# First-edge comparisons moved beside layer 0, and deeper rings where layer 2 becomes node rows

### What is the reference?

```python
# x: 50000 x 256; src, dst, edge_type: 12500 edges, dst in ascending order
h = relu(layernorm(x))
for l in range(3):                                   # layer 0, 1, 2
    e = relu((h[dst] - h[src]) @ thetas[l].T + h[src] @ phis[l].T)
    agg = segment_max(e, src); agg = where(agg < -1e30, 0, agg)
    h = relu((agg - mean(agg)) * rsqrt(var(agg) + 1e-5) * gammas[l] + betas[l])
x = x + h
h = relu(layernorm(x))
m = clifford_linear(h[src] * rel[edge_type], msg_w, msg_b) * gate[edge_type] * norm(degrees)
x = x + clifford_linear(h + segment_sum(m, dst), upd_w, upd_b)
```

### What was edited?

Four things change. The comparisons of `first_in_group` leave `layers` and run in `rank_and_layer0`, two for each chunk and as the last piece of each step of VectorE; the destinations for a group of four tiles are loaded once for two chunks. In `last_rows` the ring of loads of x has 8 slots for 4 and is filled five chunks ahead for three, in the room of `m.same`; the PSUM banks of its products are three pairs for two. The turn of stores that an indirect addition waits for is kept by tile (`need` has 100 entries for 25) and awaited before each tile's addition and not once for each group.

```diff
--- before.py
+++ after.py
@@ -181,7 +181,7 @@
         m.gates = sb("gates", [P, TILES], F32)
         m.sums = sb("sums", [P, 2, 2, CHUNKS], F32)
         m.coef = sb("coef", [P, 3, 2], F32)
-        m.need = sb("need", [1, GROUPS], I32)
+        m.need = sb("need", [1, TILES], I32)
         m.first_dst = sb("first_dst", [P, TILES], I32)
         m.scale = sb("scale", [P, TILES], F32)
         m.src_info = m.meta[:, :, 0:4].bitcast(I32)
@@ -243,8 +243,8 @@
     dve_own, pool_own = sem("dve_own0"), sem("pool_own0")
     top_ready, top_ps, dst_out = sem("top_ready"), sem("top_ps"), sem("dst_out")
     top = m.big[0:TILES, 9500:9501]
-    tops = m.big[0:1, 9600:9600 + 4 * GROUPS].rearrange("p (w g) -> p w g", w=4)
-    topi = m.big[0:1, 9800:9800 + GROUPS].bitcast(I32)
+    tops = m.big[0:1, 9600:9600 + 4 * TILES].rearrange("p (w t) -> p w t", w=4)
+    topi = m.big[0:1, 10100:10100 + TILES].bitcast(I32)
     NEG = {(0, 3), (1, 2), (2, 3)}
     BLOCK = [[0, 1, 2, 3], [1, 0, 3, 2], [2, 3, 0, 1], [3, 2, 1, 0]]
 
@@ -328,7 +328,7 @@
                 v.scalar_tensor_tensor(m.gidx[:, w, :], idc[:, w, :], float(N), idc[:, w, :], ALU.is_lt, ALU.mult)
             v.tensor_copy(m.gidx[:, 2, :], idc[:, 2, :])
             v.wait_ge(top_ps, 1)
-            chain(v.tensor_reduce(tops[:, 0, :], ps[0:1, 7, 0:TILES].rearrange("p (g u) -> p g u", u=GT), mybir.AxisListType.X, ALU.max))
+            chain(v.tensor_copy(tops[:, 0, :], ps[0:1, 7, 0:TILES]))
             chain(v.tensor_copy(topi, tops[:, 0, :]))
             chain(v.tensor_scalar(topi, topi, 9, None, ALU.arith_shift_right))
             chain(v.tensor_copy(tops[:, 1, :], topi))
@@ -526,6 +526,12 @@
 
     junk = m.meta[:, :, :].rearrange("p t w -> p (t w)")[:, 0:3 * CW].bitcast(BF16).rearrange("p (n k) -> p n k", n=6)
     keys = sb("keys_of_chunk", [P, 2, CW], I32)
+    ends = sb("ends_r", [P, 2, GW], F32)
+    junk_e = sb("junk_e", [P, (GT + 1) * GT // 2 * P], BF16)
+    first_to = sb("first_to", [P, GW], BF16)
+    before = sb("before_r", [P, TILES], F32)
+    ends_in = [sem(f"ends_in{q}") for q in range(2)]
+    compared = Signal(sem("compared"), 3)
     occ = sb("occ", [P, 2], F32)
     looked = sb("looked", [P, 2], F32)
     rankf = sb("rankf", [P, 2], F32)
@@ -546,7 +552,14 @@
                 sp.dma_start(keys[:, q % 2, :], bass.AP(tensor=m.keys.tensor, offset=c * CW, ap=[[0, P], [1, CW]]))\
                   .then_inc(keys_in[q], 16)
 
-            staged(sp, CHUNKS, SLOTS, (0, load_keys))
+            def load_ends(c, q, turn):
+
+                if q % 2 == 0:
+                    sp.wait_ge(compared.sem, compared.free(c, 3))
+                    sp.dma_start(ends[:, q // 2, :], bass.AP(tensor=m.dst_row.tensor, offset=c * CW, ap=[[0, P], [1, GW]]))\
+                      .then_inc(ends_in[q // 2], 16)
+
+            staged(sp, CHUNKS, SLOTS, (0, load_keys), (0, load_ends))
 
         @block.gpsimd
         def _(g):
@@ -580,6 +593,9 @@
         def _(v):
             chain = Chain(v, dve_own)
             v.sem_inc(occ_done.sem, occ_done.ahead)
+            v.sem_inc(compared.sem, compared.ahead)
+            v.memset(first_to[:, 0:GW - P], 1.0)
+            chain(v.tensor_copy(first_to[:, GW - P:GW], m.earlier[:, 0, 0:P]))
             v.tensor_copy(run[:, :, :, :], m.base[:, :, :, :]).then_inc(run_ready, 1)
 
             def statistics(c, q, turn):
@@ -637,8 +653,23 @@
                 for u in range(2):
                     v.tensor_scalar(row[2 * q + u][:, C_E:C_E + D], ps[:, 2, u * D:u * D + D], 0.0, None, ALU.max).then_inc(row_ready, 1)
 
-            staged(v, CHUNKS, SLOTS, (0, finish), (1, count_equal), (2, statistics), (2, scales), (1, place_edges),
-                   chain=chain, counts=(0, 0, 1, 1, 0))
+            def first_in_group(c, q, turn):
+
+                v.wait_ge(ends_in[q // 2], (turn + 1) * 16)
+                v.wait_ge(compared.sem, compared.free(c, 2))
+                settle(v, m)
+                for u in (2 * (q % 2), 2 * (q % 2) + 1):
+                    t = c * 2 + u % 2
+                    to = u * (u + 1) // 2 * P
+                    last = v.scalar_tensor_tensor(junk_e[:, to:to + u * P + P], ends[:, q // 2, 0:u * P + P], m.numbers[:, bass.ds(t, 1), 1],
+                                                  first_to[:, GW - P - u * P:GW], ALU.is_equal, ALU.mult, accum_out=before[:, bass.ds(t, 1)])
+                last.then_inc(compared.sem, 1)
+
+            staged(v, CHUNKS, SLOTS, (0, finish), (1, count_equal), (2, statistics), (2, scales), (1, place_edges), (0, first_in_group),
+                   chain=chain, counts=(0, 0, 1, 1, 0, 0))
+            v.wait_ge(compared.sem, compared.done(CHUNKS - 1))
+            chain(v.tensor_scalar(before[:, :], before[:, :], 0.0, float(2 * N), ALU.is_gt, ALU.mult))
+            chain(v.tensor_tensor(m.first_dst[:, :], before[:, :], m.numbers[:, :, 1], ALU.add))
 
         @block.scalar
         def _(a):
@@ -927,13 +958,7 @@
     junk = sb("junk_l", [P, 2, 2, CW], BF16)
     t2 = sb("t2_l", [P, 8, 2], F32)
     by_layer = range(1, L)
-    keys = summed[:, :, :, :].rearrange("p q h e -> p q (h e)")
-    junk_k = maxima[:, :, :, :].rearrange("p q h e -> p (q h e)").bitcast(BF16)
-    first_to = junk[:, 0, :, :].rearrange("p h e -> p (h e)")
-    before = sb("before_l", [P, TILES], F32)
-    keys_in = [[sem(f"keys_in{l}_{q}") for q in range(2)] for l in by_layer]
     looked_up = sem("looked_up")
-    compared = [Signal(sem(f"compared{l}"), 3) for l in by_layer]
     crow = sb("crow", [P, 2, P], F32)
     c_out = sb("c_out", [P, D], F32)
     dve_own = sem("dve_own")
@@ -964,15 +989,7 @@
                     sp.dma_start(m.projected[bass.ds(c * CW, CW), :].rearrange("(u p) k -> p u k", p=P),
                                  own[:, q, :, :]).then_inc(stored[n][q], 16)
 
-                def load_keys(c, q, turn):
-
-                    if q % 2 == 0:
-                        ahead_of = (q + 2 * n) % GT
-                        sp.wait_ge(compared[n].sem, compared[n].free(c, 3))
-                        sp.dma_start(keys[:, q // 2, :], bass.AP(tensor=m.dst_row.tensor, offset=c * P + (n * CHUNKS - ahead_of) * P,
-                                                                 ap=[[0, P], [1, GW]])).then_inc(keys_in[n][q // 2], 16)
-
-                staged(sp, CHUNKS, SLOTS, (2, load_keys), (0, store))
+                staged(sp, CHUNKS, SLOTS, (0, store))
 
         @block.gpsimd
         def _(g):
@@ -1082,11 +1099,6 @@
                 v.sem_inc(rows_ready[n].sem, rows_ready[n].ahead)
                 v.sem_inc(scanned[n].sem, scanned[n].ahead)
                 v.sem_inc(sum_ready[n].sem, sum_ready[n].ahead)
-                v.sem_inc(compared[n].sem, compared[n].ahead)
-                if n > 0:
-                    v.wait_ge(squared[n - 1].sem, squared[n - 1].done(CHUNKS - 1))
-                v.memset(first_to[:, 0:GW - P], 1.0)
-                chain(v.tensor_copy(first_to[:, GW - P:GW], m.earlier[:, 0, 0:P]))
                 for h in range(2):
                     last = v.tensor_scalar(crow[:, h, :], m.ones[:, :], m.coef[:, 2, h:h + 1], None, ALU.mult)
                 last.then_inc(c_ready, 1)
@@ -1115,22 +1127,7 @@
                     v.tensor_tensor(summed[:, q % 2, :, :], ps[:, SLOTS + q, :].rearrange("p (h e) -> p h e", h=2), maxima[:, q % 2, :, :],
                                     ALU.add).then_inc(sum_ready[n].sem, 1)
 
-                def first_in_group(c, q, turn):
-
-                    k, u = q // 2, (q + 2 * n) % GT
-                    to = u * (u + 1) // 2 * P
-                    v.wait_ge(keys_in[n][k], (turn + 1) * 16)
-                    v.wait_ge(compared[n].sem, compared[n].free(c, 3))
-                    settle(v, m)
-                    v.scalar_tensor_tensor(junk_k[:, to:to + u * P + P], keys[:, k, 0:u * P + P], m.numbers[:, bass.ds(c + n * CHUNKS, 1), 1],
-                                           first_to[:, GW - P - u * P:GW], ALU.is_equal, ALU.mult,
-                                           accum_out=before[:, bass.ds(c + n * CHUNKS, 1)]).then_inc(compared[n].sem, 1)
-
-                staged(v, CHUNKS, SLOTS, (0, first_in_group), (0, copy_rows))
-                v.wait_ge(compared[n].sem, compared[n].done(CHUNKS - 1))
-                if n == L - 2:
-                    chain(v.tensor_scalar(before[:, :], before[:, :], 0.0, float(2 * N), ALU.is_gt, ALU.mult))
-                    v.tensor_tensor(m.first_dst[:, :], before[:, :], m.numbers[:, :, 1], ALU.add)
+                staged(v, CHUNKS, SLOTS, (0, copy_rows))
                 chain(v.memset(maxima[:, 1, :, :], 0.0))
                 staged(v, CHUNKS, SLOTS, (0, scan), (0, add_own))
                 v.wait_ge(squared[n].sem, squared[n].done(CHUNKS - 1))
@@ -1148,7 +1145,9 @@
     sem = lambda n: m.sem(f"{n}_x")
     LD = 4
     XS = 4
-    xrow = sb("xrow", [P, LD, 2, D], F32)
+    XL = 8
+    PS = 3
```

(37 more changed lines are left out.)

### What did one profiled run look like?

How to read it: one execution, slowest core, us unless ns; L and a number is a source line. 1 busy time by engine, 2 the same in 40 slices (tenths; PEclk the granted TensorE clock), 3 DMA queues, 4 the chain that set the end, 5 groups by cost and what they waited for, 6 DMA issues and landing times. The chain is left out here.

```text
span 2243.3 us, 36842 instructions
## 1 busy us (share of the span) xinstructions
PE 1743.7 (78%) x9170; PEld 1442.8 (64%) x9170; DVE 1523.9 (68%) x4925; ACT 1038.7 (46%) x2746; POOL 1248.9 (56%) x1333
## 2 busy tenths in 40 slices
PE   2748788778555596998889655539999999999994
PEld 1326666667433475777667554537888888888884
DVE  2966767666478555775567666658788887777773
ACT  0004444444256732669046555535455555555552
POOL 0016777666467677667576354447776555445412
PEclk9978889898855699999999888869999999999997
DMA  2945666656554376875689556656676766777753
GB/s 65 326 159 175 199 200 203 195 189 198 151 120 107 94 201 131 97 86 155 200 93 95 68 178 185 192 167 215 215 230 227 229 223 182 177 195 188 188 182 98
DMA packets 203864, 380.14 MB, mean 169 GB/s; under 512 B 54892, under 2 KB 138910, under 8 KB 202570
## 3 DMA queue, kind: packets, MB, share of 16 engines
q0 software_dynamic: 65600, 127.71, 28.6%
q1 hardware_dynamic: 135786, 199.92, 28.3%
q10 hardware_dynamic: 2368, 51.20, 7.1%
HBM read 237.76 MB, written 196.67 MB: 194 GB/s over the span
## 5 line engine op out<-in xcount | busy, mean ns | idle before, releaser
L1494 PE MATMUL banks<-upd,wt 128*128 128x256 f32 x1568 | 373.1, 381 | 0.0
L1494 PEld LDWEIGHTS banks<-upd,wt 128*128 128x128 f32 x1568 | 300.0, 191 | 44.0 <-issue 0.3
L1421 POOL DMA_INDIRECT out<-big,first_dst x100 | 159.8, 1598 | 225.2 <-issue 129.3
L996 POOL DMA_INDIRECT own_rows<-projected,pidx x200 | 189.0, 945 | 106.9 <-PE banks L1070 45.0
L904 POOL DMA_INDIRECT meta<-node_table,gidx x200 | 198.2, 991 | 70.3 <-issue 60.6
L1433 ACT ACTIVATE h_m<-h_m,nmr_m,rstd_m 128x256 f32<-128x256 f32 x392 | 202.5, 593 | 0.4 <-DVE nmr_m L1575 0.4
L1580 DVE TENSOR_TENSOR xs<-banks,xs 128x512 f32<-128x512 f32 x196 | 134.5, 686 | 98.5 <-PE banks L1494 98.5
L1018 ACT ACTIVATE big<-summed_l 128x256 f32 (+1 forms) x200 | 81.5, 409 | 242.2 <-DVE summed_l L1115 242.2
L1061 PE MATMUL banks<-big,wt 128*128 (+1 forms) x800 | 191.1, 381 | 0.0
L1049 PE MATMUL banks<-wt,big 128*128 128x256 f32 x800 | 180.2, 385 | 12.9 <-DVE own_rows L1101 12.9
L720 PE MATMUL banks<-wt,hT 128*128 128x256 f32 x800 | 186.2, 386 | 0.0
(11 more groups left out here) (260 smaller groups left out, 4083.1 us busy)
## 6 DMA issues: line engine op xcount, KB each, us to landing
xs<-out SPq DMA_DIRECT2D x98, 512.0 KB
out<-xs SPq DMA_DIRECT2D x98, 512.0 KB, 3.3
out<-in_x ACTq DMA_DIRECT2D x50, 520.0 KB
projected<-own_rows SPq DMA_DIRECT2D x100, 256.0 KB, 3.9
out<-in_x ACTq DMA_DIRECT2D x24, 1000.0 KB
rows_f<-sorted_edges SPq DMA_DIRECT2D x50, 256.0 KB
summed_l<-dst_row SPq DMA_DIRECT2D x50, 256.0 KB
xrow<-sorted_edges SPq DMA_DIRECT2D x50, 256.0 KB, 3.6
```

The lines of the kernel that those rows point to most:

```text
L996: g.indirect_dma_start(out=rows[:, 2 * q + u, :], out_offset=None, in_=m.projected, in_offset=bass.IndirectOffsetOnAxis(ap=m.pidx[:, 2 * c ...
L1421: g.indirect_dma_start(out=m.out, out_offset=bass.IndirectOffsetOnAxis(ap=m.first_dst[:, t:t + 1], axis=0), in_=rows[:, t, :], in_offset=N ...
L1494: last = pe.matmul(ps[:, 2 + b, n * D:n * D + D], hT[:, c % 2, 2 * b + n, kh * P:kh * P + P], m.upd[:, kh, :], start=False, stop=True, ski ...
```

### What were the times without the change?

| what | us or share |
|---|---|
| time, median of 3 runs | 2250.31 (2248.34 to 2251.4) |
| the profiled execution | 2244.99, span 2243.3 |
| TensorE busy | 1743.7 (78%) |
| VectorE busy | 1523.9 (68%) |
| ScalarE busy | 1038.7 (46%) |
| GpSimd busy | 1248.9 (56%) |
| indirect additions to the output (L1421), mean of one | 1.598 |
| granted TensorE clock, mean | 0.897 |
| DMA moved | 380.14 MB, mean 169 GB/s |

### What was predicted before the run?

No engine was taken as full in `last_rows`, TensorE as nearly full in the projections, GpSimd's issues as setting layer 0's pace. Sum: 2250 - 35 - 7 + 5 - 2 = 2211 us, range 2192 to 2236.

### Faster or slower?

New time over old: 0.9908, so faster.

The changed kernel took 2228.69 us, median of 6 runs (2225.61 to 2238.73), beside 2250.86 us for the kernel before; the ratio is 0.9908, 95% interval 0.9887 to 0.9929. The profiled executions have spans of 2243.3 us before and 2224.7 us after, 18.6 us less.

| stage | ends with | before | after | difference |
|---|---|---|---|---|
| setup, counting, layer 0 | last scatter of sorted edges | 608.2 | 642.6 | +34.4 |
| `first_maxima` | first activation of `layers` | 149.7 | 150.1 | +0.4 |
| `layers` (1 and 2) | first activation of `last_rows` | 518.3 | 499.7 | -18.6 |
| `last_rows` | first gather of the last stage | 220.1 | 190.3 | -29.8 |
| `nodes_and_messages` | end | 747.0 | 742.0 | -5.0 |

What follows compares the result with a forecast made beforehand.

Steps and rivals of the forecast that it cites:

- the term for layer 0: Beside layer 0: two comparisons a chunk on VectorE, 62 us in all, mostly hide as GpSimd sets the pace; 5 us charged.
- two other terms: Layers 1 and 2: TensorE's waits on row copies go, 7 us saved; at the end, last additions start earlier, 2 us saved.
- This step: In `last_rows`, loading x five chunks ahead uncouples loads from stores; with a third pair of banks, 35 us saved.
- The other half of the step: In `last_rows`, a third pair of banks shortens VectorE's 19.5 us wait for TensorE's banks; part of the 35 us.
- The forecast's named way to the slow side: All 62 us of comparisons fall on layer 0's path and the loads give only 30: about 2275 us; slower had 0.04.
- The mechanism named: In the projections of layers 1 and 2, TensorE's 12.9 us of waits on row copies queued behind comparisons go away.
- The third point: In layer 1 the look-ups on GpSimd end about as late, so layers 1 and 2 save 7 us.
- The end: Two or more of the last additions, 1.6 us each, start before the last stores: 2 us saved after extra register loads.

### Why the direction was right and the size half of what was forecast

The forecast was 2211 us in a range of 2192 to 2236, faster; the kernel took 2228.69 us. It summed four terms, 35 us less where layer 2 becomes node rows, 7 us less in layers 1 and 2, 5 us more beside layer 0, 2 us less at the end: 39 us less. The traces show 29.8 less, 18.6 less, 34.4 more and 5.0 less, and 0.4 more in a stage that nothing touched: 18.6 us less between the profiled spans, 22 us between the medians. That the time fell inside the range is in part luck: the term for layer 0 was 29 us too small, and 15 us of that came back where two other terms forecast too little gain.

**The main cause of the gain is the deeper ring of loads in `last_rows`.** Put alone into the kernel before, the new rings made it 28.7 us faster (ratio 0.9884), and the stage took 190.9 us for 220.1. VectorE had waited 48.1 us there for loads of x that stood in the issue order behind a store, which itself waited for a finished row; five ahead, no wait for a load is left. This step was right, and 35 us was a little much. How much of the gain is the loads' and how much the higher clock that TensorE had in the shorter stage stays open; the last section has what the traces show of it. The other half of the step, that a third pair of PSUM banks shortens the wait for TensorE, was wrong: with the new loads and only two pairs the stage took 188.1 us, and the wait grew from 19.5 us before to 36.9 us with two pairs and 38.6 us with three. The engines release one another in a loop, and with the wait for loads gone, part of it turned up as a wait for TensorE. The loop is in the timeline after:

```profile
1383.18 0.66 PE L1245 MATMUL banks<-ident,big 128*128 128x128 f32 x4 [1.03 <-ACT big L1211]
...
1384.99 0.69 DVE L1288 TENSOR_TENSOR x<-banks,same 128x512 f32<-128x512 f32 x1 [0.20 <-PE banks L1252]
...
1387.43 0.16 DVE L1302 SCALAR_TENSOR_TENSOR nmr_x<-mv_x,rstd_x 128x2 f32<-128x2 f32 x1
...
1387.63 1.09 ACT L1223 ACTIVATE hrow<-x,nmr_x,rstd_x 128x256 f32<-128x256 f32 x2 [0.54 <-DVE nmr_x L1302]
...
1388.62 1.08 ACT L1211 ACTIVATE big<-big,coef 128x256 f32<-128x256 f32 x2
...
1389.75 0.44 PE L1245 MATMUL banks<-ident,big 128*128 128x128 f32 x2 [1.03 <-ACT big L1211]
```

TensorE's products release VectorE's additions, these the scales, these ScalarE's normalising, and behind that in ScalarE's order stand the features that release TensorE again: 1389.75 - 1383.18 = 6.57 us for two chunks, 3.29 us each. The stage runs at (1466.6 - 1304.0) / 49 = 3.32 us a chunk (3.92 before). The forecast had 3.7 us before, which is 185 us over 50 though that stretch holds some 47 chunks, and 3.0 us after, from 2.3 us of VectorE's work and a guess for the hand-overs. VectorE's work is 115.41 us in 156 us, which at 3.32 us a chunk is 2.46 us.

**The term that failed is layer 0: 5 us forecast, 34.4 us measured.** The forecast read VectorE's 73.8 us of waits for gathers as room and GpSimd's 20.2 us of waits for VectorE as a sign that GpSimd sets the pace. The second is true and the first is not, because the comparisons were not put where VectorE waits. They stand between `place_edges` and `finish`, where GpSimd's next scatter waits for them, and behind that scatter stand its next gathers, whose landing is what VectorE waits for: a loop of 19.1 us over two chunks. Three numbers show that the place is the cause. GpSimd's wait for finished rows went from 25.7 to 64.2 us, 38.5 us more for a stage 34.4 us longer. The other two are from a second chip, where the comparisons cost 29.3 us. With every comparison run twice in that place, and no load more, layer 0 took 36.8 us more again. With the same comparisons and loads ahead of the statistics in VectorE's order, where it waits for gathers, the stage took 21.7 us less, and the whole 2195.86 us, ratio 0.9790, 20.4 us below the change with them behind it and two pairs of banks, on the same chip. In that version 7.6 of the 29.3 us stay; whether they are the 25 added loads' or what does not fit into the waits is not shown. The Trainium skill, in "PSUM — Partial Sum Buffer", section "Engine vs sequencer instructions", says that the queues of ScalarE, VectorE and GpSimd are strictly first in, first out; the two orders of the same comparisons, 21.7 us apart, agree.

The forecast's named way to the slow side was this one, with the whole 62 us exposed and 2275 us. The 62 us added durations; from start to start the comparisons take 47.5 us, of which 34 showed. One chunk's four rows have durations of 0.35, 0.08, 0.48 and 0.08 us, 0.99 us in sum, and take 0.70 us from the first start to the next instruction, so 0.29 us overlap. The Trainium skill, in "Perfetto Trace Analysis", section "Optimizing Scalar/DVE Operations", gives VectorE a fixed overhead of about 60 ns for each instruction on SBUF and says that the profile shows about twice this, as the half that acknowledges the write overlaps the next instruction. For four instructions that is 0.24 us, an estimate from that page, and the rows' 0.29 us is near it.

**Layers 1 and 2: 7 us forecast, 18.6 us measured.** The mechanism named, row copies that queue behind comparisons on VectorE, was right, and an experiment bears it out: with the loads of destinations and VectorE's waits for them put back, but not the comparisons' instructions, the projections took 88.0 and 87.5 us, as after the change (88.1 and 88.3 us), and not 95.9 and 96.4 us as before. The stage took 490.1 us; with the comparisons it takes 510.3 us and without them 490.3 us, both on another chip. The size was off in two ways. The 12.9 us of TensorE's idle time was taken as the most that could come back, but the projections became 7.8 and 8.1 us shorter, 15.9 us in all. And before, the row copies ended behind TensorE: the last one started 4.4 us after the last product started (1119.6 against 1115.2 us), after the change 0.4 us, so that layer 2's gathers follow 4.1 us behind the last product and not 8.0. The third point held: in layer 1 the look-ups on GpSimd run on until the first gather, and of 7.8 us only 6.2 came back.

**The end: 2 us forecast, 5.0 us measured,** 4.1 of them behind the last result, since two additions of 1.86 us from start to start go ahead of the last stores. This, too, repeats: from the last result to the end it is 24.9 to 25.1 us in four more kernels with the turns kept by tile. The other 0.9 us is not accounted for. The extra register loads do not show: additions behind one another stay 1.86 us apart.

### What carries over to other kernels?

Idle time of an engine is room only at the place in its program order where it waits. Before putting work onto it, follow its next release: if the work stands between the arrival it waits for and the signal that leads to the next such arrival, the idle time is part of a loop and the work makes the loop longer. Here, on one chip, two comparisons a chunk cost 29.3 us behind the wait and 7.6 us ahead of it, while in another stage 84 us of waits of VectorE for loads left TensorE's projections at 88 us each.

In a queue that issues in order, a load behind a store is as late as what the store waits for. Deepen the ring until the load is issued ahead of that store; here that took away 48.1 us of waits. Then find the next loop across the engines before a second resource is added, since here a third pair of banks gave nothing.

### What did the runs show of the hardware?

In `last_rows` the granted clock of TensorE was higher in the shorter stage: 0.84 in the stretch before, 0.97 after, and 0.96, 0.96, 0.98 and 0.99 in the same stretch of the kernels with the new rings on the second chip. These are means of two levels, 1.00 at 2.4 GHz and 0.50 at 1.2 GHz. TensorE's busy share hardly differs (102.14 of 185 us, 84.67 of 156 us); its time for about the same number of matmuls fell by 17 us. In the kernel with the loads put back into `layers` the clock was 0.88, and the whole stage took 195.9 us for 187 to 193.

Most of that kernel's lower clock lies in one stretch near the start of the stage. There, with the new rings, it was 0.69 where the changed kernel had 0.97. The first fence is the changed kernel, the second the one with the loads put back, each with VectorE's first additions in that stretch:

```profile
1302.00:1340.00 38.00, 21.75 (x157) 19.37 (x156) 29.26 (x92) 21.91 (x49) 22.12 (x23) 0.97 0.58 181
...
L1288 DVE TENSOR_TENSOR x<-banks,same x12: 658/692/693, 1304.0 to 1337.4; 128x512 f32<-128x512 f32 x12
```

```profile
1302.00:1340.00 38.00, 25.18 (x119) 22.26 (x120) 24.62 (x80) 22.60 (x50) 20.72 (x22) 0.69 0.62 193
...
L1307 DVE TENSOR_TENSOR x<-banks,same x10: 691/692/692, 1303.1 to 1338.9; 128x512 f32<-128x512 f32 x10
```

`last_rows` has the same code in both. A chunk took (1337.4 - 1304.0) / 11 = 3.04 us at 0.97 and (1338.9 - 1303.1) / 9 = 3.98 us at 0.69, which is no faster than the 3.92 us of the kernel before at 0.84. Later in that kernel it took (1464.5 - 1342.9) / 36 = 3.38 us at 0.96. By a straight line through these rates, the step from 0.97 back to 0.84 would cost some 0.3 to 0.4 us a chunk, of the 0.60 us that a chunk gained; this is an estimate from short stretches, and it would put at the clock half or more of what the stage gained. The gain itself stands, since the new rings alone bring it in the measured times. What raised the clock, and why it was low in that one stretch, no run separates.
